# The last tile of a transformer block with adaptive LayerNorm: in halves of 256 tokens, with a last step in blocks of 128

## Chip, cores, metric

One core of a Trainium2 chip. The metric is the device time of one execution in microseconds; lower is better. PE is TensorE, PEld its weight loads, DVE is VectorE, ACT is ScalarE, POOL is GpSimd, SP is SyncE, which here only issues transfers.

## What is computed

```python
# x (64, 64, 256), c (64, 256): 64 sequences of 64 tokens, 256 features, 16 heads
ada = silu(c) @ W_ada + b_ada                      # 6 vectors of 256 for each sequence
h = ln(x) * (1 + scale_msa) + shift_msa
x = x + gate_msa * attention(h)                    # softmax attention, projection
h = ln(x) * (1 + scale_mlp) + shift_mlp
x = x + gate_mlp * (gelu(h @ W_fc1 + b_fc1) @ W_fc2 + b_fc2)     # 256 -> 1024 -> 256
scale, shift = split(act_quant(c) @ weight_quant(w_proj).T + b_proj, 2)
out = x * rsqrt(mean(x * x) + eps) * rms_weight * (1 + scale) + shift
```

## The kernel before

The 4096 tokens are worked on in 8 tiles of 512 tokens (`TILES` = 8, `TOK` = 512), in four blocks of 128 tokens each (`NS` = 4). The program is written out by hand for each engine, with semaphores; each engine runs `body(t, ...)` for turns t = 0 to 9. In turn t an engine does the attention of tile t, the second LayerNorm and the MLP of tile u = t - 1, and the end (gate, residual, final norm, store) of tile w = t - 2. Turns 2 to 6 are a loop. Turn 8 (`TILES`) has no attention left, only the LayerNorm and MLP of tile 7 and the end of tile 6; turn 9 has only the end of tile 7. So from turn 8 on the engines have nothing but one tile's chain, whose steps depend on each other.

The steps of turns 8 and 9, by engine and line:

- DVE `gated` (L1159) multiplies the two PSUM banks of the projection, `proj0` and `proj1` (256 tokens each), by the gate; POOL L1399 adds the residual and so makes `x1`.
- DVE `statistics` (L942 to L953), POOL `power` (L1294, the power -0.5), DVE `normalised` for two blocks (L985) and ACT for the two others (L767) make `hn`; PE transposes it into two banks (L462), each with all 512 tokens of half the features. DVE `columns` (L959) multiplies by the scale, POOL `shift_columns` (L1301) adds the shift, ACT `rounded` (L832) rounds to the fp32r type, and DVE `remainder` (L968) takes the difference, since every product is made of three (high times high, high times low, low times high).
- PE `fc1` (L477): 8 groups of 128 hidden features, 6 matmuls of 512 columns each, in the two `gb` banks. ACT `gelu` reads each bank twice (L815, L817), DVE `rest` (L1096) takes the difference.
- PE `fc2_0` (L507, tokens 0 to 255) and `fc2_1` (L477, tokens 256 to 511): 48 matmuls of 256 columns each, in the two `tb` banks. `fc2_1` of a tile is issued at the start of the turn after; in the turns of the loop it lies between other work, and in turn 9 it is all that PE does.
- The end of a tile, for 256 tokens at a time: DVE `rows_in` (L973) adds the bias, POOL `gate_and_add` (L1310, L1312), ACT `squares` (L760), POOL `mean_square` (L1342, L1294), DVE `scale_rows` (L1130), POOL `shift_rows` (L1349), and SP stores (L376). The per-token vectors for it, `vec2`, are read from DRAM by SP (L439), 2 transfers of 768 KB for each tile.

PSUM has eight banks: two `gb` and two `tb`, given out in turn by the class `Ring`, and four in `lg`, which hold the attention's logits. Turns 8 and 9 do not use `lg`. Each engine executes its instructions in their order, so one that waits holds up all behind it.

## Time and profile before

| | |
|---|---|
| median of 3 runs | 475.99 us (473.65 to 476.19) |
| the profiled execution, its time | 475.37 us |
| its span (first to last instruction) | 473.6 us |
| PE busy | 416.4 us (88% of the span) |
| DVE, ACT, POOL busy | 331.8, 263.4, 187.6 us |
| mean granted TensorE clock | 0.965 of full speed |

The time includes 1.8 us that lie outside the span. All stretches below are in microseconds from the span's start. The last projection ends near 421, so what is called the tail here runs from 421 to 473.6.

### The profile page before, as it was taken

Reading aid. Unit: us, or ns where it says so; the run is one execution under the profiler, and the core shown is the slowest. Engines: PE = TensorE matmul, PEld = TensorE weight load, DVE = VectorE, ACT = ScalarE, POOL = GpSimd, SP = SyncE. Lnnn points to the kernel's source line nnn. Section 1 sums busy time; section 2 is a strip of 40 time slices with the busy share of each in tenths; the row PEclk is TensorE's granted clock in tenths of the full one; section 3 lists DMA queues with packets and bytes.
Section 4 is the critical chain, followed back from the end, with each engine's and each line's share of the span. In section 5 each row is a group of like instructions: output and inputs, shape, how many; then the busy total and the mean of one; then the engine's idle time right before and its main releaser. Section 6 shows DMA issues by size and latency. Waiting matters only on the chain.

```text
span 473.6 us, 12762 instructions
## 1 busy us (share of the span) xinstructions
PE 416.4 (88%) x5236; PEld 340.4 (72%) x5236; DVE 331.8 (70%) x640; ACT 263.4 (56%) x425; POOL 187.6 (40%) x166
## 2 busy tenths in 40 slices
PE   3778766999999999999999999999999999895890
PEld 2557554788787878787877877787877787693690
DVE  3957896965688668966697668865896678357413
ACT  2236427682848563864477375846486438712830
POOL 3200434122645157243725273515633472128325
PEclk9899979899999999999999999999999999996896
DMA  8804036320310641038101721074104600520431
GB/s 254 273 3 108 1 113 136 88 49 18 74 46 24 158 92 44 6 103 160 44 0 44 174 50 44 22 156 90 44 22 113 132 3 1 137 46 0 105 74 44
DMA packets 25148, 36.69 MB, mean 77 GB/s; under 512 B 5920, under 2 KB 15584, under 8 KB 24864
## 3 DMA queue, kind: packets, MB, share of 16 engines
q1 hardware_dynamic: 23568, 35.49, 30.7%
q10 hardware_dynamic: 1552, 0.80, 0.8%
q8 instruction: 21, 0.34, 0.3%
q14 instruction: 7, 0.06, 0.0%
HBM read 31.50 MB, written 4.78 MB: 77 GB/s over the span
## 4 chain that ended last, share of the span: by engine, by line
PE 61%; ACT 15%; DVE 14%; issue 4%; POOL 4%; DMA 1%; POOLq 0%; SPq 0%; ACTq 0%; DVEq 0%
PE gb L477 32%; PE tb L477 9%; ACT pT L805 5%; PE gb L507 4%; PE lg L534 4%; PE lg L531 3%; PE tb L507 2%; ACT qk L789 2%; DVE v L1139 2%; PE lg L583 2%; DVE stage L1067 2%; PE gb L583 2%; ACT pT L760 1%; ACT qk L793 1%; DVE hn L1159 1%
## 5 line engine op out<-in xcount | busy, mean ns | idle before, releaser
L815 ACT ACTIVATE gT_hi<-gb,b1T 128x512 fp32r<-128x512 f32 x64 | 44.0, 688 | 50.8 <-PE gb L477 48.1
L477 PE MATMUL gb<-hT_hi,W_hi 128*128 128x512 f32 x128 | 56.0, 438 | 6.1 <-DVE hT_lo L968 3.7
L1294 POOL TENSOR_TENSOR rs<-ve,halves 128x4 f32<-128x4 f32 x16 | 18.5, 1158 | 101.9 <-DVE ve L953 101.9
L1399 POOL TENSOR_TENSOR x<-x_res,hn 128x512 f32<-128x512 f32 x16 | 20.7, 1315 | 79.9 <-DVE hn L1159 79.9
L1301 POOL TENSOR_TENSOR whole<-hS,mod 128x512 f32<-128x512 f32 x32 | 38.8, 1232 | 33.5 <-DVE hS L959 22.5
L477 PE MATMUL gb<-hT_hi,W_lo 128*128 128x512 f32 x128 | 52.0, 406 | 0.0
L477 PE MATMUL gb<-hT_lo,W_hi 128*128 128x512 f32 x128 | 51.9, 405 | 0.0
L1096 DVE TENSOR_TENSOR gT_lo<-whole,gT_hi 128x512 fp32r<-128x512 f32 x64 | 44.1, 708 | 8.9 <-ACT whole L817 8.9
L817 ACT ACTIVATE whole<-gb,b1T 128x512 f32<-128x512 f32 x64 | 43.6, 681 | 0.0
L1102 DVE TENSOR_REDUCE nmax<-lg 128x32 f32<-128x2048 f32 x16 | 36.6, 2287 | 7.9 <-PE lg L534 7.9
L477 PEld LDWEIGHTS gb<-hT_hi,W_hi 128*128 128x128 f32 x128 | 24.9, 195 | 20.6 <-ACT whole L817 9.4
L507 PE MATMUL tb<-W_hi,gT_hi 128*128 128x256 f32 x128 | 38.1, 298 | 0.0
L968 DVE TENSOR_TENSOR hT_lo<-whole,hT_hi 128x512 fp32r<-128x512 f32 x32 | 29.1, 946 | 12.3 <-ACT hT_hi L832 12.2
L1349 POOL TENSOR_TENSOR xo<-xo,vec 128x512 f32<-128x512 f32 x16 | 23.7, 1478 | 33.5 <-DVE xo L1130 33.5
L477 PE MATMUL tb<-W_hi,gT_hi 128*128 128x256 f32 x128 | 36.5, 285 | 0.0
L507 PE MATMUL tb<-W_lo,gT_hi 128*128 128x256 f32 x128 | 35.9, 280 | 0.0
L477 PE MATMUL tb<-W_lo,gT_hi 128*128 128x256 f32 x128 | 35.9, 280 | 0.0
L477 PE MATMUL tb<-W_hi,gT_lo 128*128 128x256 f32 x128 | 35.9, 280 | 0.0
L507 PE MATMUL tb<-W_hi,gT_lo 128*128 128x256 f32 x128 | 35.9, 280 | 0.0
L825 ACT COPY v<-gb 64x256 f32<-64x256 f32 x32 | 11.7, 366 | 42.3 <-PE gb L477 42.0
L805 ACT ACTIVATE pT<-lg 128x2048 f32<-128x2048 f32 x16 | 30.1, 1882 | 9.1 <-PE lg L531 9.0
L477 PE MATMUL gb<-hT_hi,Wqkv_hi 128*128 128x512 f32 x64 | 27.7, 433 | 7.1 <-DVE v L1139 2.3
(162 smaller groups left out, 1169.2 us busy)
## 6 DMA issues: line engine op xcount, KB each, us to landing
vec<-scr SPq DMA_DIRECT2D x16, 768.0 KB, 8.3
gate<-scr SPq DMA_DIRECT2D x16, 512.0 KB, 6.4
out_rows<-xo SPq DMA_DIRECT2D x16, 256.0 KB, 2.2
x_in<-in_x SPq DMA_DIRECT2D x7, 512.0 KB, 3.6
vec<-in_w_fc SPq DMA_DIRECT2D x2, 1024.0 KB, 9.7
stage<-in_w_qkv SPq DMA_DIRECT2D x1, 768.0 KB, 8.1
qk<-in_w_ada SPq DMA_DIRECT2D x1, 512.0 KB, 5.5
pT<-in_w_ada SPq DMA_DIRECT2D x2, 256.0 KB, 8.8
```

Source lines behind the costliest of these rows:

```text
L477: last = mm(dst, stationary(a, k), moving(b, k), start=(k == 0 and n == 0), stop=(k == chunks - 1 and n == len(PAIRS_HI_LO) - 1))
L507: last = mm(bank[:, s * D:(s + 1) * D], src[a][:, k, tok:tok + P], w[b][:, k, 0:D], start=(k == 0 and s == 0 and n == 0), stop=(k == chunk ...
L534: last = mm(lg[half, i, cols], qall[strip, c, tk], both, start=True, stop=True, skip_group_check=True)
L805: nc.scalar.activation(pT[:, c * NI:(c + 1) * NI, :], lg[:], ACT.Exp).then_inc(*logit.signal_emptied(f"sT{c}", t))
L815: nc.scalar.activation(gT[0][:, j, :], gemm.bank(n, t)[:], ACT.Gelu_apprx_tanh, bias=b1T[:, j:j + 1])
L817: nc.scalar.activation(whole[:, j % WHOLE, :], gemm.bank(n, t)[:], ACT.Gelu_apprx_tanh, bias=b1T[:, j:j + 1]).then_inc(*gemm.signal_emptie ...
L968: v.tensor_tensor(dst[1][:, c, :], hw[:, c, :], dst[0][:, c, :], ALU.subtract).then_inc(ready, 1)
L1096: v.tensor_tensor(gT[1][:, j, :], whole[:, j % WHOLE, :], gT[0][:, j, :], ALU.subtract).then_inc(g_ready, 1)
L1102: v.tensor_reduce(nmax[:, c, :, :], lg[:].rearrange("p i (b m) -> p i b m", b=NB), AX.X, ALU.max, negate=True).then_inc(*logit.signal_empt ...
L1301: g.tensor_tensor(hw[:, c, :].rearrange("p (b n) -> p b n", b=NB), hS[:, c, :].rearrange("p (b n) -> p b n", b=NB), mod[:, c, :].unsqueeze ...
L1349: g.tensor_tensor(xo[:, s, :], xo[:, s, :], vec2[:, s, 2, :], ALU.add).then_inc(y_ready, 1)
L1399: g.tensor_tensor(x1[:, s, :], x_res[:, s, :], o[:, s, :], ALU.add).then_inc(x1_ready, 1)
```

## The change

Turn 9 is gone, and turn 8 is written anew for every engine as `last_turn()`. What it does:

- The last tile's LayerNorm and MLP run in two halves of 256 tokens (`a` = 0, 1). The gate, the residual add, the statistics, the scale and the shift of a half are all on DVE, one after another; the two additions were on POOL. Each transposed bank holds one half's 256 tokens with all their features. ACT no longer normalises any block.
- `fc1` works on 256 tokens and puts two groups of hidden features into one bank. It uses the four banks of `lg`, filled twice. The matmuls have 256 columns in place of 512, so there are 96 of them in place of 48, and the Gelu has 32 instructions of 256 elements in place of 16 of 512.
- `fc2` runs in four blocks of 128 tokens, each with a bank of its own (two `tb`, two `gb`), 24 matmuls of 256 columns each. The number of matmuls is as before.
- The end of the last tile runs by block on DVE, with POOL only for the power: gate, add, (ACT squares), scale, shift, store. The product of bias and gate and the residual are added ahead, by two POOL instructions of 1024 elements, into `last_x`, which lies in `x_in`.
- The last tile's vectors have a place of their own (`last_vec`, in `qk`), and SP reads them as soon as PE has finished the logits `sT1` of the last tile. New semaphores serve all this.

```diff
-                    {-1: ("",), TILES: ("q", "k", "v", "den", "num", "proj")},
-                    ["k0", "q0", "aux", "k1", "q1", "bv", "v0", "v1", "den0", "num0", "proj0", "proj1"])
+                    {-1: ("",)},
+                    {0: ["k0", "q0", "aux", "k1", "q1", "bv", "v0", "v1", "den0", "num0", "proj0", "proj1"],
...
-                    {-1: ("fc", "max"), 0: ("fc",), 1: ("fc2_1",), TILES - 1: ("h1",), TILES: ("max", "h1")})
+                    {-1: ("fc", "max"), 0: ("fc",), 1: ("fc2_1",), TILES - 1: ("h1",)},
+                    {TILES: ["fc2_1", "rows0", "rows1"]})
...
+        half_names = [f"half{a}_{i}" for a in range(2) for i in range(NI)]
+        halves_ring = Ring([lg[:, i, :] for i in range(NI)], [sem(f"half_filled{i}") for i in range(NI)],
+                           [sem(f"half_emptied{i}") for i in range(NI)], [], {}, {TILES: half_names})
...
-            body(TILES + 1, attn=False, mlp=False, late=True, more=False)
...
+            def last_turn():
+                sp.wait_ge(hT2_ready, LAST * KC)
+                sp.dma_start(mod2[:], mods(LAST, 4)).then_inc(mod2_in, 16)
+                sp.wait_ge(*logit.filled("sT1", LAST))
+                for h in range(2):
+                    sp.dma_start(last_vec[h * SEQ:(h + 1) * SEQ, :, :, :],
+                                 row(scr_v, LAST)[h, :, 2:5, :].partition_broadcast(SEQ)).then_inc(last_vec_in, 16)
+                store(LAST - 1, 0)
+                store(LAST - 1, 1)
+                for s in range(NS):
+                    sp.wait_ge(block_y, s + 1)
+                    sp.dma_start(row(out_v, LAST)[:, s, :], last_x[:, s, :]).then_inc(block_stored, 16)
...
+                def half_columns(a):
+                    pe.wait_ge(last_hT2, a + 1)
+                    for i in range(NI):
+                        n = f"half{a}_{i}"
+                        wait(pe, *halves_ring.free(n, t))
+                        for x in range(2):
+                            col = (2 * i + x) * P
+                            last = product(halves_ring.bank(n, t)[:, half_cols(x)],
+                                           lambda s, k: W1[s][:, k, col:col + P],
+                                           lambda s, k: hT2[s][:, k, half_cols(a)], KC)
+                        last.then_inc(*halves_ring.signal_filled(n, t))
...
+                def block_rows(s):
+                    ring = misc if s < 2 else gemm
+                    n = f"rows{s}"
+                    wait(pe, *ring.free(n, t))
+                    for i in range(NI):
+                        pe.wait_ge(g_half, s // 2 * NI + i + 1)
+                        for k in (2 * i, 2 * i + 1):
+                            for m, (a, b) in enumerate(PAIRS_HI_LO):
+                                last = mm(ring.bank(n, t)[:, 0:D], gT[a][:, k, s * P:(s + 1) * P], W2[b][:, k, :],
+                                          start=(k == 0 and m == 0), stop=(k == FC - 1 and m == len(PAIRS_HI_LO) - 1))
+                    last.then_inc(*ring.signal_filled(n, t))
...
+                def last_turn():
+                    rows_out(misc, "fc2_1", t, gT, W2, 0, FC)
+                    half_features(0)
+                    half_features(1)
+                    wait(pe, *logit.emptied("pv", LAST))
+                    half_columns(0)
+                    half_columns(1)
+                    for s in range(NS):
+                        block_rows(s)
...
+                def half_rounded(a):
+                    act.wait_ge(last_shifted, a + 1)
+                    nc.scalar.copy(hT2[0][:, :, half_cols(a)], stage[:, a, :].rearrange("p (c n) -> p c n", c=KC)
+                                   ).then_inc(last_hi, 1)
...
+                def half_gelu(a):
+                    for i in range(NI):
+                        n = f"half{a}_{i}"
+                        if a == 1:
+                            act.wait_ge(g_half, i + 1)
+                        act.wait_ge(*halves_ring.filled(n, t))
+                        for x in range(2):
+                            j = 2 * i + x
+                            nc.scalar.activation(gT[0][:, j, half_cols(a)], halves_ring.bank(n, t)[:, half_cols(x)],
+                                                 ACT.Gelu_apprx_tanh, bias=b1T[:, j:j + 1])
+                            last = nc.scalar.activation(whole[:, i, half_cols(x)],
+                                                        halves_ring.bank(n, t)[:, half_cols(x)],
+                                                        ACT.Gelu_apprx_tanh, bias=b1T[:, j:j + 1])
+                        last.then_inc(*halves_ring.signal_emptied(n, t))
...
+                def last_turn():
+                    squares(w, 0)
+                    half_rounded(0)
+                    half_rounded(1)
+                    half_gelu(0)
+                    squares(w, 1)
+                    half_gelu(1)
+                    for s in range(NS):
+                        act.wait_ge(block_x2, s + 1)
+                        nc.scalar.activation(hn[:, s, :], last_x[:, s, :], ACT.Square, scale=float(D) ** -0.5,
+                                             accum_out=ssq[:, s:s + 1]).then_inc(block_ssq, 1)
...
+                def half_gated(a):
+                    n, s = f"proj{a}", half_rows(a)
+                    dve.wait_ge(*gemm.filled(n, LAST))
+                    v.tensor_tensor(o[:, s, :], gemm.bank(n, LAST)[:].rearrange("p (s f) -> p s f", s=2),
+                                    gate1[:, s, 1, :], ALU.mult).then_inc(*gemm.signal_emptied(n, LAST))
+                    dve.wait_ge(*gemm.emptied(n, LAST))
+                    return last_link(v.tensor_tensor(x1[:, s, :], x_res[:, s, :], o[:, s, :], ALU.add))
+                def half_normalised(a):
+                    dve.wait_ge(last_rstd, a + 1)
+                    for s in (2 * a, 2 * a + 1):
+                        v.tensor_scalar(hn[:, s, :], x1[:, s, :], mv2[:, s, 0:1], rs2[:, s:s + 1], ALU.subtract,
+                                        ALU.mult).then_inc(hn2_ready, 1)
+                def half_modulated(a):
+                    n, b = f"h2_{a}", slice(a * NB // 2, (a + 1) * NB // 2)
+                    def vectors(first):
+                        return mod2[:, first:first + KC, b].unsqueeze(3).broadcast_to([P, KC, NB // 2, SEQ])
+                    dve.wait_ge(*gemm.filled(n, t))
+                    v.tensor_tensor(half_view(hS[:, a, :]), half_view(gemm.bank(n, t)[:]), vectors(KC), ALU.mult
+                                    ).then_inc(*gemm.signal_emptied(n, t))
+                    dve.wait_ge(*gemm.emptied(n, t))
+                    v.tensor_tensor(half_view(stage[:, a, :]), half_view(hS[:, a, :]), vectors(0), ALU.add
+                                    ).then_inc(last_shifted, 1)
+                def half_remainder(a):
+                    dve.wait_ge(last_hi, a + 1)
+                    v.tensor_tensor(hT2[1][:, :, half_cols(a)], stage[:, a, :].rearrange("p (c n) -> p c n", c=KC),
+                                    hT2[0][:, :, half_cols(a)], ALU.subtract).then_inc(last_hT2, 1)
+                def half_rest(a, i):
+                    dve.wait_ge(*halves_ring.emptied(f"half{a}_{i}", t))
+                    v.tensor_tensor(gT[1][:, 2 * i:2 * i + 2, half_cols(a)],
+                                    whole[:, i, :].rearrange("p (x n) -> p x n", x=2),
+                                    gT[0][:, 2 * i:2 * i + 2, half_cols(a)], ALU.subtract).then_inc(g_half, 1)
+                def block_added(s):
+                    ring, n = (misc if s < 2 else gemm), f"rows{s}"
+                    if s == 0:
+                        dve.wait_ge(last_base, 1)
+                    dve.wait_ge(*ring.filled(n, t))
+                    v.tensor_tensor(mlp_rows[:, s, :], ring.bank(n, t)[:, 0:D], last_vec[:, s, 0, :], ALU.mult
+                                    ).then_inc(*ring.signal_emptied(n, t))
+                    dve.wait_ge(*ring.emptied(n, t))
+                    v.tensor_tensor(last_x[:, s, :], last_x[:, s, :], mlp_rows[:, s, :], ALU.add
+                                    ).then_inc(block_x2, 1)
+                def block_scaled(s):
+                    dve.wait_ge(block_rms, s + 1)
+                    done = last_link(v.scalar_tensor_tensor(last_x[:, s, :], last_x[:, s, :], rms[:, s:s + 1],
+                                                            last_vec[:, s, 1, :], ALU.mult, ALU.mult))
+                    dve.wait_ge(last_step, done)
+                    v.tensor_tensor(last_x[:, s, :], last_x[:, s, :], last_vec[:, s, 2, :], ALU.add
+                                    ).then_inc(block_y, 1)
...
+                def last_turn():
+                    dve.wait_ge(gate1_in, TILES * 32)
+                    dve.wait_ge(x_res_ready, TILES)
+                    dve.wait_ge(x1_kept, LAST)
+                    dve.wait_ge(last_step, half_gated(0))
+                    half_statistics(0)
+                    second = half_gated(1)
+                    half_normalised(0)
+                    dve.wait_ge(last_step, second)
+                    half_statistics(1)
+                    dve.wait_ge(mod2_in, TILES * 16)
+                    half_modulated(0)
+                    half_normalised(1)
+                    half_remainder(0)
+                    half_modulated(1)
+                    rows_in(misc, "fc2_1", t, b2, mlp_rows[:, 2:4, :])
+                    half_remainder(1)
+                    scale_rows(w, 0)
+                    half_rest(0, 0)
+                    half_rest(0, 1)
+                    half_rest(0, 2)
+                    half_rest(0, 3)
+                    half_rest(1, 0)
+                    scale_rows(w, 1)
+                    half_rest(1, 1)
+                    half_rest(1, 2)
+                    half_rest(1, 3)
+                    block_added(0)
+                    for s in range(1, NS):
+                        block_added(s)
+                        block_scaled(s - 1)
+                    block_scaled(NS - 1)
...
+                def last_turn():
+                    pool.wait_ge(vec2_in, LAST * 32)
+                    pool.wait_ge(x1_kept, LAST)
+                    gate_and_add(0, w, misc.emptied("fc2_0", u), mlp_rows, vec2[:, :, 0, :], mlp_gated, xo, xo,
+                                 x2_ready)
+                    half_power(0)
+                    mean_square(w, 0)
+                    half_power(1)
+                    gate_and_add(1, w, misc.emptied("fc2_1", t), mlp_rows, vec2[:, :, 0, :], mlp_gated, xo, xo,
+                                 x2_ready)
+                    shift_rows(w, 0)
+                    pool.wait_ge(last_vec_in, 32)
+                    pool.wait_ge(x_res_ready, TILES)
+                    g.tensor_tensor(last_x[:], last_vec[:, :, 0, :], b2[:].unsqueeze(1).broadcast_to([P, NS, D]),
+                                    ALU.mult).then_inc(last_bias, 1)
+                    pool.wait_ge(last_bias, 1)
+                    g.tensor_tensor(last_x[:], last_x[:], x1[:], ALU.add).then_inc(last_base, 1)
+                    mean_square(w, 1)
+                    shift_rows(w, 1)
+                    for s in range(NS):
+                        block_power(s)
```

`half_rows(a)` is blocks 2a and 2a + 1, `half_cols(a)` the 256 tokens of half a. `half_features(a)` is four transposes; `half_statistics(a)` is L942 to L953 for two blocks; `half_power(a)` is one `power` of 128x2; `block_power(s)` adds epsilon to one column (128x1) and takes the power of it.

How the order of instructions moves, at three places. First DVE from the last product of attention on, before (`hn` here is the gated projection at L1159 and the normalised rows at L985; `pT` is `fc2_1` of tile 6 with its bias):

```order
243 L1159 TENSOR_TENSOR hn<-gb,gate 128x512 x2
244 L942 BN_STATS st<-x 128x6 x4
245 L946 MEMSET waited 128x1
246 L948 BN_AGGR mv<-st 128x2 x4
247 L952 TENSOR_SCALAR nm<-mv 128x4
248 L953 TENSOR_SCALAR ve<-mv 128x4
249 L985 TENSOR_SCALAR hn<-x,mv,rs 128x256 x2
250 L959 TENSOR_TENSOR hS<-gb,mod 128x512 x2
251 L973 TENSOR_TENSOR pT<-tb,b 128x512
252 L968 TENSOR_TENSOR hT_lo<-whole,hT_hi 128x512 x2
253 L1130 SCALAR_TENSOR_TENSOR xo<-xo,rms,vec 128x256 x2
```

And the same place of the changed kernel, up to the first half's last step:

```order
243 L1369 TENSOR_TENSOR hn<-gb,gate 128x512
244 L1372 TENSOR_TENSOR x<-x_res,hn 128x512
245 L1377 BN_STATS st<-x 128x6 x2
246 L1379 MEMSET waited 128x1
247 L1381 BN_AGGR mv<-st 128x2 x2
248 L1383 TENSOR_SCALAR ve<-mv 128x2
249 L1369 TENSOR_TENSOR hn<-gb,gate 128x512
250 L1372 TENSOR_TENSOR x<-x_res,hn 128x512
251 L1390 TENSOR_SCALAR hn<-x,mv,rs 128x256 x2
...
256 L1401 TENSOR_TENSOR hS<-gb,mod 128x512
257 L1404 TENSOR_TENSOR stage<-hS,mod 128x512
259 L1410 TENSOR_TENSOR hT_lo<-stage,hT_hi 128x2x256
```

The first half's `remainder` (L1410) now comes before the second half's columns, and the statistics of the first half before the second half's gate.

Second, POOL in the last turn of the changed kernel, from `gate_and_add` for the first 256 tokens of tile 6 on (L1548 is the power, L1596 the added epsilon, L1603 the added shift):

```order
72 L1564 TENSOR_TENSOR pT<-pT,vec 128x512
73 L1566 TENSOR_TENSOR xo<-xo,pT 128x512
74 L1548 TENSOR_TENSOR rs<-ve,halves 128x2
75 L1596 TENSOR_TENSOR msq<-ssq,epss 128x2
76 L1548 TENSOR_TENSOR rms<-msq,halves 128x2
77 L1548 TENSOR_TENSOR rs<-ve,halves 128x2
78 L1564 TENSOR_TENSOR pT<-pT,vec 128x512
79 L1566 TENSOR_TENSOR xo<-xo,pT 128x512
80 L1603 TENSOR_TENSOR xo<-xo,vec 128x512
81 L1634 TENSOR_TENSOR x_in<-qk,b 128x1024
82 L1637 TENSOR_TENSOR x_in<-x_in,x 128x1024
83 L1596 TENSOR_TENSOR msq<-ssq,epss 128x2
```

POOL's `gate_and_add` of tile 6 now stands ahead of the power for the last tile's LayerNorm, where it stood behind it, and the two instructions of 1024 elements stand ahead of the second mean square of tile 6.

Third, the end of the program. POOL before, for the last 256 tokens:

```order
89 L1310 TENSOR_TENSOR pT<-pT,vec 128x512
90 L1312 TENSOR_TENSOR xo<-xo,pT 128x512
91 L1342 TENSOR_TENSOR msq<-ssq,epss 128x2
92 L1294 TENSOR_TENSOR rms<-msq,halves 128x2
93 L1349 TENSOR_TENSOR xo<-xo,vec 128x512 x2
```

DVE in the changed kernel, for the last two blocks of 128 tokens:

```order
278 L1426 TENSOR_TENSOR pT<-gb,qk 128x256
279 L1429 TENSOR_TENSOR x_in<-x_in,pT 128x256
280 L1435 SCALAR_TENSOR_TENSOR x_in<-x_in,rms,qk 128x256
281 L1438 TENSOR_TENSOR x_in<-x_in,qk 128x256
282 L1435 SCALAR_TENSOR_TENSOR x_in<-x_in,rms,qk 128x256
283 L1438 TENSOR_TENSOR x_in<-x_in,qk 128x256
```

The gate, the addition and the shift of the last tokens have gone from POOL, at 512 elements, to DVE, at 256.

## Rows read from the trace of the kernel before

**Rows 1.** Chain that ended last, 421 to 440: start us, us, what.

```profile
421.23 0.70 DVE hn L1159
...
422.09 2.54 POOL x L1399 x2
...
424.65 1.41 DVE st L942 x4
...
426.83 1.03 POOL rs L1294
...
429.63 0.67 PE gb L462 x4
...
438.85 1.28 ACT L815
```

**Rows 2.** Timeline of PE: start, us, line, names, shape, count [idle before <-releaser].

```profile
434.75 0.76 PE L477 MATMUL gb<-hT_hi,W_hi 128*128 128x512 f32 x1 [3.70 <-DVE hT_lo L968]
...
439.57 0.63 PE L477 MATMUL gb<-hT_hi,W_lo 128*128 128x512 f32 x1
441.46 0.50 PE L477 MATMUL gb<-hT_hi,W_hi 128*128 128x512 f32 x1 [1.26 <-ACT whole L817]
...
450.47 0.28 PE L507 MATMUL tb<-W_hi,gT_hi 128*128 128x256 f32 x1
```

**Rows 3.** The chain that ended last, from 462 on.

```profile
462.06 0.70 DVE pT L973
...
462.83 1.45 POOL pT L1310
...
465.71 0.42 ACT pT L760
...
466.69 0.20 POOL msq L1342
...
466.96 0.71 POOL rms L1294
```

**Rows 4.** Windows: granted clock is the number after POOL busy.

```profile
427.00:428.00 1.00, 0.45 (x4) 0.24 (x3) 0.12 (x1) 0.00 (x0) 0.92 (x2) 1.00 0.00 0
...
430.00:431.00 1.00, 1.00 (x7) 0.65 (x5) 0.61 (x1) 0.20 (x1) 0.76 (x1) 0.62 0.00 0
...
440.00:441.00 1.00, 0.20 (x1) 0.00 (x0) 0.00 (x0) 0.99 (x3) 1.00 (x1) 0.76 0.00 0
```

**Rows 5.** Timeline of SP's queue.

```profile
407.94 1.27 SPq L439 DMA_DIRECT2D vec<-scr  x2
...
470.95 0.38 SPq L376 DMA_DIRECT2D out_rows<-xo  x1
```

**Rows 6.** Timeline of DVE: instructions with and without POOL beside them.

```profile
348.07 1.38 DVE L985 TENSOR_SCALAR hn<-x_in,mv,rs 128x256 f32<-128x256 f32 x4
...
435.25 2.93 DVE L1130 SCALAR_TENSOR_TENSOR xo<-xo,rms,vec 128x256 f32<-128x256 f32 x2 [0.60 <-POOL rms L1294]
...
442.05 0.87 DVE L1130 SCALAR_TENSOR_TENSOR xo<-xo,rms,vec 128x256 f32<-128x256 f32 x2
```

**Rows 7.** Timeline of POOL, beside the slower row of group 6.

```profile
435.19 1.28 POOL L1310 TENSOR_TENSOR pT<-pT,vec 128x512 f32<-128x512 f32 x1
```

**Rows 8.** Timeline of PE, a gap in turn 0.

```profile
49.67 0.65 PE L591 MATMUL lg<-pT,v 128*32 128x64 f32 x31 [2.04 <-issue]
```

**Rows 9.** Windows, two stretches of turn 1.

```profile
82.00:83.00 1.00, 0.64 (x2) 0.57 (x3) 0.90 (x6) 0.64 (x1) 0.00 (x0) 0.55 0.00 0
...
85.00:86.00 1.00, 1.00 (x5) 0.74 (x4) 0.86 (x5) 0.70 (x2) 0.00 (x0) 0.75 0.00 0
```

**Rows 10.** Timeline of ACT: two Gelu instructions, one behind the other.

```profile
440.14 0.69 ACT L815 ACTIVATE gT_hi<-gb,b1T 128x512 fp32r<-128x512 f32 x1
440.73 0.68 ACT L817 ACTIVATE whole<-gb,b1T 128x512 f32<-128x512 f32 x1
```

**Rows 11.** DMA issues of the page: KB each, median us from issue to landing.

```profile
vec<-scr SPq DMA_DIRECT2D x16, 768.0 KB, 8.3
```

101 lines of the change are left out of this document (81 added, 20 removed).

## The prediction, on record before the changed kernel ran

> **What bounds the kernel now.** I read the chain of waits first, from the last projection (421) to the end (473.6), then the timelines of that stretch engine by engine, since only there does the change act: the turns up to 7 keep their instructions, except that the last projection's gate and residual move into the new turn. The tail is 52 us of one chain in three parts.
>
> The first part runs from 421.2 to 434.75 [rows 1, 2]. The reader sees DVE and POOL hand 512 tokens to and fro: gate 0.70, residual add 2.54, statistics from 424.65, the power 1.03, two normalised blocks, transposes 0.67, scale, shift, rounding, remainder. PE has only `fc2_1` of tile 6 (48 matmuls) in this time and then idles.
>
> The second part is PE's, from 434.75 to 462.04. The 96 matmuls of `fc2` from 450.47 to the DVE step at 462.06 make 0.1207 a matmul of 256 columns [rows 2, 3]. The 48 of `fc1`, with 512 columns, are worth 96 of these, so the work is 192 x 0.1207 = 23.2. The other 4.1 of the 27.3 are two losses. The first 12 of `fc1` took from 434.75 to 440.20 (439.57 + 0.63), 5.45 for 2.9 of work, because the granted clock fell from full to half within 430 to 431 and rose again within 440 to 441 [rows 2, 4]: 2.5 lost. Then PE stood still for 1.26 until ACT had emptied a bank [rows 2]: ACT was late, since it did the squares of tile 6, which POOL brought late, and loaded the Gelu's table at 438.85 [rows 1].
>
> The third part, 462.04 to 473.6, is 11.6: bias, gate and residual on POOL, squares, mean square, scale, shift, all for 256 tokens, and the last store, issued at 470.95, 2.65 before the span's end [rows 3, 5].
>
> **The change, part by part.** The start of `fc1`. The first projection bank is ready where it was; DVE's gate starts at 421.2. Gate 0.70; the residual add on DVE has no row, I bound it by 0.70 (the gate, 512 elements from PSUM) and 0.87 (512 elements in two instructions of 256) [rows 1, 6] and take 0.7; statistics of two blocks half of 1.41, plus 0.5 for the small steps; so 423.9. The power is one of 128x2, 0.71 [rows 3]: 424.7. POOL's `gate_and_add` of tile 6 stands ahead of it, two instructions of about 1.28 [rows 7]; the `fc2_0` that it needs is issued ahead of the projection, so it can start before 421.2 and is through by 423.8 at the latest. DVE meanwhile gates and adds the second half (1.4) and normalises the first: 0.35 a block where POOL is quiet, from the four in 1.38 [rows 6], so 426.1. If POOL is not quiet it is 427.1. Neither shows, since PE is in `fc2_1` until 427.45 [rows 4]. So the new chain waits for PE, with about 1 us to spare. Transposes 0.67 [rows 1] to 428.15, scale 0.70 and shift 0.7 on DVE with a hand-over between, 429.7; rounding 0.65 on ACT, 430.35, in which DVE normalises the second half (0.7); remainder 0.7; PE starts at 431.2 instead of 434.75. **3.55 won.** What left the path is POOL's add of 2.54, POOL's shift, and half of each of the other steps.
>
> PE's stretch. The work stays 23.2 (as many columns; the weight loads are those of `fc2`'s matmuls, which have the same 0.1207). The Gelu wait should go: four banks instead of two, so PE never waits for the first half, and the second half's banks are needed 5.8 later. The low clock: PE now idles from 427.45 to 431.2 but for two groups of transposes, at most 2.4 in one piece. A gap of 2.04 in turn 0 left the clock at full [rows 8]; in turn 1 the clock fell within 82 to 83 and was back within 85 to 86, about 3.1 of half clock after PE had started again, which costs 1.5 [rows 9]. The ends are 0 and the 2.5 of before; I take 1.5, as the gap is nearest to those of turn 1. PE ends at 431.2 + 23.2 + 1.5 = 455.9. **Of the 4.1 lost, 2.6 are won.**
>
> Does ACT keep up? The second half's rounding ends near 433.3, the table load (1.28) near 434.6. Then 32 Gelus, the two squares (0.98 from 465.71 to 466.69) and one remainder (0.7). A Gelu of 512 elements follows the one before after 0.59 [rows 10]; a square of 256 takes 0.42, 0.49 with its sum [rows 3]. I take 0.42 for 256: 13.4, so the last remainder is there at 449.7. PE needs it for the last quarter of block 2, at 431.2 + 11.6 + 1.5 + 5.8 + 2.2 = 452.3. **Nothing lost** up to 0.50 a Gelu; at 0.59 (no saving at all) it comes at 455.2, and the end 2.9 later.
>
> The end. After PE's last matmul, all for 128 tokens: gate 0.45 and add 0.45 on DVE (half of 0.87, bound below by half of 0.70), square 0.49, epsilon 0.20, power of one column 0.55 (from 0.71 for two and 1.03 for four; at most 0.71), scale 0.44, shift 0.45, and eight hand-overs of 0.05 to 0.07, 0.45: 3.5 [rows 1, 3, 6]. DVE has 1.95 of work for a block and PE sends one every 2.9, so no queue builds up. The store is issued at 459.4. I leave its 2.65 as it is [rows 5]: end at 462.05, 6.15 behind PE where it was 11.55. **5.4 won.** The page "DMA: Bandwidth & Descriptors" of the Trainium skill (Anatomy of one DMA) gives a fixed 2.0 us and the bytes over 436 GB/s; by an estimate from it half the bytes save 0.3, and the end would be at 461.75. The trace's 2.65 for 256 KB agrees with that form (2.0 + 0.6).
>
> **Sum:** 3.55 + 2.6 + 5.4 = 11.55. The profiled execution took 475.37, so 463.8; it lies 0.6 under the median of 475.99, from which the sum gives 464.4.
>
> What I cost at nothing. The added passes of DVE, by the idle time it has beside PE's stretch. POOL's two instructions of 1024 elements (2.5 each, as the two of 512 in [rows 1]): they end near 443.6, and block 0 needs them at 447. The new vectors' transfer, 2 x 768 KB behind the pair issued at 407.94: 8.3 each pair [rows 5, 11], so landed near 426 and needed at 438.
>
> **The rivals.**
>
> *DVE and POOL in each other's way.* DVE's two `scale_rows` took 2.93 while POOL worked on 512 elements, and 0.87 alone [rows 6, 7]. In the new turn the second `scale_rows` stands ahead of three remainders and waits for POOL's mean square, which is behind both long instructions. Undisturbed it is ready at 444.5. If POOL loses the time of the four remainders beside it and 1.0 in the power (3.8), and `scale_rows` takes 2.93, then 448.3 + 2.9 + 2.1 = 453.3 for the last remainder against 452.3: 1.0 lost, 465.4. If it doubles POOL's 2 x 2.5 as well, 5 more, near 469. The page "SBUF — State Buffer" of the Trainium skill (Who interferes with whom) says that a DVE instruction with two SBUF inputs and a GpSimd instruction that reads SBUF exclude each other for a whole instruction; the slower row agrees with it. Chance 0.10.
>
> *The new transfer delays the old.* If the vectors of tiles 6 and 7 share the queue evenly, tile 6's land near 425 instead of 417. POOL's `gate_and_add`, now ahead of the power, ends at 428, the power at 428.8, the first rows at 429.5: transposes 2.0 to 2.7 late, and more half clock. 467.5. Against it: the old pair is issued first. Chance 0.10.
>
> *ACT bounds the middle*, at over 0.50 a Gelu: up to 467.3. Chance 0.08.
>
> *The change keeps only half of it*, by further waits between the short steps (PE for `g_half`, DVE's order): 468 to 471. Chance 0.10.
>
> *Slower.* One mechanism: the two long POOL instructions wait for the new vectors; behind them on POOL is tile 6's mean square, for it DVE's `scale_rows`, behind that three remainders, and for those PE. If the vectors land after 443.5 instead of 426, each further us is one us of time, and from 455 on the kernel is slower than before. A landing 45 us after its issue against the 8.3 of the profile's page: chance 0.03.
>
> **How the numbers follow.** The forecast holds with 0.59: its own range is 462 (clock never down, 1.5 and the store's 0.3, some of the spread of the runs) to 466 (half clock as before, 1.0, a slower small step here and there). The range over all, 461.3 to 469.0, takes in ACT, POOL and the delayed transfer and leaves out the upper half of the fourth rival and the last. Changes under 0.5% (2.4 us) can't be told from none here; only the last rival and the worst of the fourth get there: faster 0.94, same 0.02, slower 0.04.
>
> **What would show it.** First matmul of the lg banks at 431.2, not before 433 if POOL is late. No gap of PE over 0.3 between it and 456. Granted clock back at full by 435. Gelu instructions of 256 at 0.42 or less from start to start. The last store issued 3.5 behind PE's last matmul. Wrong if PE waits for `g_half` in block 2, if POOL's first power ends after 426, or if the first Gelu comes after 436.

## The result and the profile after

The changed kernel takes **461.4 us** (median of 4 runs, 460.5 to 462.1) against 476.1 (473.7 to 477.3) for the kernel before on the same chip: ratio **0.969**, 95% interval 0.966 to 0.972. Forecast were 464.4 and a range of 461.3 to 469.0, so the time lies 3.0 under the forecast and only just inside the range. Its profiled execution took 460.53, with a span of 458.7.

For the comparison I use one measure that is free of what lies ahead of the change, the **tail**: from DVE's first gate of the last projection (`hn<-gb,gate`, at 421.23 before [rows 1] and at 419.00 after) to the end of the span. Before it is 473.6 − 421.23 = 52.4 us, after 458.7 − 419.0 = **39.7**. So the change won 12.7 in the tail, where the prediction's sum was 11.55. The other 2.2 of the difference between the two profiles lie ahead of the tail; experiment 10 comes back to them.

The chain of waits after, from the last turn's first work on:

```profile
419.56 5.63 PE tb L532 x48
...
427.86 0.90 PE gb L736 x4
428.76 12.93 PE lg L532 x96
441.69 5.69 PE tb L762 x48
447.38 5.71 PE gb L762 x48
...
453.12 0.43 DVE pT L1426
...
453.57 0.44 DVE x_in L1429
...
454.03 0.42 ACT hn L1009
...
455.56 0.49 DVE x_in L1435
...
456.08 0.43 DVE x_in L1438
```

It answers to [rows 1, 2, 3]. POOL's 2.54 for the residual add and its 1.03 for the power are gone from it. From 428.7 to 453.1 it is PE alone, without a hole: the table load and the Gelus, on the chain before, are off it. Behind PE stand 3.4 us of short steps and then the store, where 11.6 stood before. The only wait of PE from 427 on is the one for the second half's rows, ahead of the transposes at 427.86; there is none behind it.

Windows after, with the columns of [rows 4] (the granted clock is the number behind POOL's busy time):

```profile
428.00:429.00 1.00, 1.00 (x5) 0.71 (x5) 0.74 (x2) 0.00 (x0) 0.00 (x0) 0.57 0.00 0
429.00:430.00 1.00, 1.00 (x6) 1.00 (x6) 0.97 (x2) 0.00 (x0) 0.00 (x0) 0.50 0.06 16
...
432.00:433.00 1.00, 1.00 (x10) 1.00 (x9) 1.00 (x2) 0.99 (x4) 0.92 (x2) 1.00 0.00 0
```

The half clock (1.2 GHz) falls into the first columns again, from 428 to 432, as it did from 430 to 441 before [rows 4]. The chain's 12.93 for 96 matmuls are 1.3 more than the 11.6 of 96 at the full clock: the low clock cost 1.3, where 1.5 was predicted.

ACT's timeline after, the table load, the first two and the last two Gelus:

```profile
430.88 1.28 ACT L992 ACT_TABLE_LOAD   x1
432.18 0.48 ACT L992 ACTIVATE gT_hi<-lg,b1T 128x256 fp32r<-128x256 f32 x1
432.55 0.47 ACT L994 ACTIVATE whole<-lg,b1T 128x256 f32<-128x256 f32 x1
...
443.70 0.70 ACT L992 ACTIVATE gT_hi<-lg,b1T 128x256 fp32r<-128x256 f32 x1
444.05 0.71 ACT L994 ACTIVATE whole<-lg,b1T 128x256 f32<-128x256 f32 x1
```

One reads the starts here, not the durations: from start to start it is 0.36 the whole way, while the recorded duration grows from 0.48 to 0.71. Predicted were 0.42. Of 512 elements it was 0.59 [rows 10], so half the elements cost 0.6 of the time.

DVE's timeline after, and POOL's beside it:

```profile
427.84 0.69 DVE L1410 TENSOR_TENSOR hT_lo<-stage,hT_hi 128x512 fp32r<-128x512 f32 x1
...
430.90 1.83 DVE L1410 TENSOR_TENSOR hT_lo<-stage,hT_hi 128x512 fp32r<-128x512 f32 x1
...
434.48 8.64 DVE L1416 TENSOR_TENSOR gT_lo<-whole,gT_hi 128x512 fp32r<-128x512 f32 x5
...
444.52 2.98 DVE L1416 TENSOR_TENSOR gT_lo<-whole,gT_hi 128x512 fp32r<-128x512 f32 x3
```

```profile
430.89 1.29 POOL L1564 TENSOR_TENSOR pT<-pT,vec 128x512 f32<-128x512 f32 x1 [4.85 <-DVE pT L1113]
...
434.64 1.68 POOL L1603 TENSOR_TENSOR xo<-xo,vec 128x512 f32<-128x512 f32 x1 [0.76 <-DVE xo L1270]
436.27 2.89 POOL L1634 TENSOR_TENSOR x_in<-qk,b 128x1024 f32<-128x1024 f32 x1
439.24 2.73 POOL L1637 TENSOR_TENSOR x_in<-x_in,x 128x1024 f32<-128x1024 f32 x1
```

The row of five hides how they differ. In shorter windows they stand one by one (the first and the fifth take 0.68):

```profile
435.24 1.63 DVE L1416 TENSOR_TENSOR gT_lo<-whole,gT_hi 128x512 fp32r<-128x512 f32 x1
436.79 2.92 DVE L1416 TENSOR_TENSOR gT_lo<-whole,gT_hi 128x512 fp32r<-128x512 f32 x1
439.63 2.89 DVE L1416 TENSOR_TENSOR gT_lo<-whole,gT_hi 128x512 fp32r<-128x512 f32 x1
```

The same instruction of DVE takes 0.69 alone, 1.83 beside POOL's of 1.29, 1.63 beside its shift and 2.9 beside each of its two long ones. Both of these remainders end 0.55 behind the end of POOL's instruction (439.71 for 439.16, 442.52 for 441.97): they stood until it was done. This is the collision that the prediction priced as a rival, but it is mostly DVE that pays: POOL's long pair lost 0.85 (2.89 and 2.73 for the 2.43 and 2.34 of experiment 9), DVE's five remainders 5.2. PE did not wait for it. The last remainder ends at 447.5, and PE comes to block 2 at 447.38 and needs it only for its last quarter, 2 us later. The fourth, the last one of the first half, had less to spare: it ended at 442.52, and PE needed it for the last quarter of block 0, near 443.8.

### The profile page after: what moved, and what is told of

Same layout as the page of the kernel before. It is cut to its first block, busy times and chain, and to the rows that moved or that the text cites. A ratio compares the mean times of both kernels' runs of the same rounds, so it can differ in the third digit from the quotient of the medians.

```text
span 458.7 us, 12890 instructions
## 1 busy us (share of the span) xinstructions
PE 412.6 (90%) x5284; PEld 341.0 (74%) x5284; DVE 340.8 (74%) x657; ACT 263.2 (57%) x438; POOL 182.4 (40%) x162
## 4 chain that ended last, share of the span: by engine, by line
PE 63%; DVE 16%; ACT 14%; issue 4%; DMA 1%; POOL 1%; SPq 0%; POOLq 0%; ACTq 0%; DVEq 0%
PE gb L532 29%; PE tb L532 9%; ACT pT L909 5%; PE gb L562 4%; PE lg L589 4%; PE lg L586 3%; PE lg L532 3%; ACT qk L893 2%; DVE v L1279 2%; PE lg L638 2%; PE gb L638 2%; DVE stage L1207 2%; DMA x_in<-in_x 1%; ACT L1043 1%; PE gb L762 1%
## 5 line engine op out<-in xcount | busy, mean ns | idle before, releaser
L919 ACT ACTIVATE gT_hi<-gb,b1T 128x512 fp32r<-128x512 f32 x56 | 38.6, 689 | 49.3 <-PE gb L532 46.9
L1548 POOL TENSOR_TENSOR rs<-ve,halves 128x4 f32<-128x4 f32 (+1 forms) x17 | 18.8, 1108 | 100.4 <-DVE ve L1093 97.5
L532 PE MATMUL gb<-hT_hi,W_hi 128*128 128x512 f32 x112 | 48.1, 429 | 1.1 <-issue 1.0
L532 PE MATMUL gb<-hT_lo,W_hi 128*128 128x512 f32 x112 | 45.3, 404 | 0.0
L532 PE MATMUL gb<-hT_hi,W_lo 128*128 128x512 f32 x112 | 44.8, 400 | 0.0
L1236 DVE TENSOR_TENSOR gT_lo<-whole,gT_hi 128x512 fp32r<-128x512 f32 x56 | 38.4, 709 | 0.7 <-ACT whole L921 0.7
L1603 POOL TENSOR_TENSOR xo<-xo,vec 128x512 f32<-128x512 f32 x14 | 21.6, 1543 | 34.5 <-DVE xo L1270 34.5
L562 PE MATMUL tb<-W_hi,gT_hi 128*128 128x256 f32 x112 | 33.6, 300 | 0.0
L532 PE MATMUL tb<-W_hi,gT_hi 128*128 128x256 f32 x112 | 32.1, 286 | 0.0
L586 PEld LDWEIGHTS lg<-qk 32*128 32x128 f32 x1024 | 31.4, 187 | 0.3
L532 PE MATMUL tb<-W_lo,gT_hi 128*128 128x256 f32 x112 | 31.4, 281 | 0.0
L532 PE MATMUL tb<-W_hi,gT_lo 128*128 128x256 f32 x112 | 31.4, 281 | 0.0
L562 PE MATMUL tb<-W_lo,gT_hi 128*128 128x256 f32 x112 | 31.4, 280 | 0.0
L562 PE MATMUL tb<-W_hi,gT_lo 128*128 128x256 f32 x112 | 31.3, 280 | 0.0
```

What stands on the lines that cost most here:

```text
L532: last = mm(dst, stationary(a, k), moving(b, k), start=(k == 0 and n == 0), stop=(k == chunks - 1 and n == len(PAIRS_HI_LO) - 1))
L562: last = mm(bank[:, s * D:(s + 1) * D], src[a][:, k, tok:tok + P], w[b][:, k, 0:D], start=(k == 0 and s == 0 and n == 0), stop=(k == chunk ...
L586: last = mm(lg[:, i, tk], both, qall[strip, c, tk], start=False, stop=True, skip_group_check=True)
L919: nc.scalar.activation(gT[0][:, j, :], gemm.bank(n, t)[:], ACT.Gelu_apprx_tanh, bias=b1T[:, j:j + 1])
L1236: v.tensor_tensor(gT[1][:, j, :], whole[:, j % WHOLE, :], gT[0][:, j, :], ALU.subtract).then_inc(g_ready, 1)
L1548: g.tensor_tensor(dst, src, halves[:, 0:src.shape[1]], ALU.pow).then_inc(ready, 1)
```

## The experiments

Each profile is read by its tail. "PE's end" is the end of its last matmul, counted from the first gate as the tail is.

| kernel | time, median (range) | ratio to before, 95% | tail | PE's end |
|---|---|---|---|---|
| before | 476.1 (473.7 to 477.3) | 1 | 52.4 | 40.8 |
| after | 461.4 (460.5 to 462.1) | 0.969 (0.966 to 0.972) | 39.7 | 34.1 |
| 1 before, PE kept busy | 476.3 (474.4 to 479.5) | 0.998 (0.995 to 1.000) | 53.8 | 42.3 |
| 2 before, squares behind Gelus | 474.3 (472.2 to 475.2) | 0.997 (0.993 to 1.001) | 50.9 | 39.3 |
| 3 before, both | 472.8 (469.5 to 474.5) | 0.993 (0.989 to 0.997) | 49.6 | 37.4 |
| 4 after, PE kept busy | 462.5 (460.3 to 464.6) | 0.969 (0.965 to 0.973) | 38.7 | 32.8 |
| 5 after, columns wait for both halves | 467.5 (465.2 to 471.1) | 0.977 (0.972 to 0.982) | 43.5 | 37.9 |
| 6 after, residual add on POOL | 464.3 (462.6 to 465.9) | 0.973 (0.967 to 0.979) | 40.0 | 34.3 |
| 7 after, end in 256 tokens | 466.4 (465.2 to 467.3) | 0.979 (0.973 to 0.985) | 42.0 | 34.2 |
| 8 after, 16 Gelus more | 466.8 (465.2 to 467.8) | 0.979 (0.973 to 0.985) | 42.6 | 36.1 |
| 9 after, vectors issued late | 473.1 (471.1 to 475.7) | 0.990 (0.987 to 0.994) | 48.7 | 43.1 |
| 10 after, again | 462.5 (462.0 to 464.6) | 0.974 (0.968 to 0.980) | 40.0 | 34.4 |
| 11 after, woven | 463.1 (460.4 to 466.7) | 0.973 (0.968 to 0.978) | 40.2 | 34.2 |
| 12 after, woven, POOL's order changed | 463.4 (462.1 to 464.8) | 0.975 (0.969 to 0.981) | 39.4 | 32.9 |

The ratios come from several sessions and chips (the medians of the kernel before in them lie between 476.1 and 478.3), and part of their scatter lies ahead of the tail.

### Was the half clock a loss of the kernel before? (1, 2, 3, 4)

The prediction split the 4.1 us that PE lost before into 2.5 of half clock and 1.26 of waiting for ACT [rows 2], as if each had its own price. Experiment 1 takes the half clock away with dummy matmuls into an idle bank:

```diff
+                    if not attn:
+                        wait(pe, *logit.emptied("pv", u))
+                        keep_busy(16)
                     pe.wait_ge(hn2_ready, (u + 1) * NS)
                     to_features(gemm, "h2_0", t, hn)
                     to_features(gemm, "h2_1", t, hn)
+                    if not attn:
+                        keep_busy(28)
```

> The kernel before, with 16 matmuls of 256 columns ahead of the last tile's transposes and 28 behind them, so that PE is busy until its first layer starts (their result is not used). The prediction counted 2.5 us of half clock as a loss of its own: by that theory the tail goes from 52.4 to 49.9 us. Rival: ACT was late (its first Gelu started at 440.14, behind squares and table load), so the two groups done early at full clock only wait longer for it, and the tail stays within 0.3 us of 52.4; the change could then win back 4.1 us of PE's stretch only because ACT's start moved too.

Measured: the tail is 1.4 us *longer*. ACT's and PE's timelines of this kernel, and two of its windows:

```profile
437.89 1.28 ACT L825 ACT_TABLE_LOAD   x1
439.19 0.69 ACT L825 ACTIVATE gT_hi<-gb,b1T 128x512 fp32r<-128x512 f32 x1
```

```profile
436.41 0.39 PE L477 MATMUL gb<-hT_hi,W_lo 128*128 128x512 f32 x1
440.50 0.51 PE L477 MATMUL gb<-hT_hi,W_hi 128*128 128x512 f32 x1 [3.70 <-ACT whole L827]
```

```profile
441.00:442.00 1.00, 1.00 (x5) 0.81 (x4) 1.00 (x4) 0.61 (x2) 0.00 (x0) 0.68 0.78 262
444.00:445.00 1.00, 1.00 (x5) 0.77 (x4) 0.69 (x1) 0.05 (x1) 0.00 (x0) 0.61 0.37 124
```

PE did its first 12 matmuls at the full clock, in 3.0 us, and was through 3.7 us before the first Gelus were. The first Gelu started 18.98 behind the first gate, as before (18.91): the half clock had not been what made it late. The clock was still full through the 3.7 us of waiting. It fell once PE had taken up work again at 440.50, and was at half from 441.4 to 444.8: the other 36 matmuls took 10.71, where before they took 9.16 (6.09 + 3.07, chain of waits). That is where the 1.4 went. So the 2.5 us of half clock had lain beside ACT's own lateness, and the 1.26 was only what stuck out.

Experiment 2 removes ACT's lateness instead: the squares of tile 6 go behind the first two banks' Gelus.

```diff
-                if late and not attn:
-                    squares(w, 1)
                 if mlp:
                     gelu(fc1_names[0:2])
+                if late and not attn:
+                    squares(w, 1)
```

> The kernel before, with ScalarE's squares of the second half moved behind the Gelus of the first two fc1 banks. Theory (TensorE's 1.26 us of waiting for Gelu came from ScalarE's own order, squares and then the table, not from TensorE's half clock): the first Gelu starts when its bank is there, the wait of 1.26 us goes, and the tail is 51.1 us against 52.37 before. Rival (prediction: the half clock costs 2.5 us by itself and the wait follows from it): the first Gelu starts no earlier than about 438.9, and the tail stays within 0.3 us of 52.4.

The tail is 50.9, 1.4 less. The first Gelu starts 16.5 behind the gate, when its bank is there, and PE's wait for ACT is 0.3 now, but the first 12 matmuls still take 4.9 (chain of waits) where at the full clock they took 3.0 (experiment 1). Experiment 3 has both edits:

> The same with the dummy matmuls that kept TensorE's clock full in the run before. Theory (the half clock and the late Gelu lie side by side, so that either alone taken away gives little and both together give their sum): the tail is 48.6 to 49.3 us, 3 to 3.8 less than before, where the dummies alone gave +1.4 and the move alone gives -1.3. Rival (each has its own price whatever the other does): the two single results add up, a tail of 52.3 to 52.6 us.

PE's end is 3.4 earlier than before (37.4 for 40.8), where the single edits gave +1.5 and −1.5: they don't add up, as the theory said. But the tail falls by 2.8 only, just outside the 3 to 3.8 expected. POOL's timeline shows why:

```profile
453.80 1.29 POOL L1320 TENSOR_TENSOR pT<-pT,vec 128x512 f32<-128x512 f32 x1 [10.86 <-DMA vec<-scr]
```

Behind the faster PE the next wait showed: tile 7's vectors, issued behind a store of tile 6 and on the chain with 9.70 us, come too late for the third part. The changed kernel issues them ahead of those stores.

Experiment 4, the changed kernel with 16 dummy matmuls between the two halves' transposes:

```diff
                     half_features(0)
+                    wait(pe, *logit.emptied("pv", LAST))
+                    keep_busy(16)
                     half_features(1)
-                    wait(pe, *logit.emptied("pv", LAST))
```

> The changed kernel with 16 matmuls of 256 columns put into PE's idle stretch between the two groups of transposes (their result is not used). Theory: the half clock of 428.4 to 431.5 comes from that idle stretch and costs 1.3 us on PE's path, so with it filled the granted clock stays full and the tail goes from 39.7 to 38.4 us. Rival: PE's later work hides the slow start (it would wait for the Gelu anyway), and the tail stays at 39.7; or the clock falls all the same.

The tail is 1.0 less and PE's end 1.3 earlier: with the Gelu wait gone, the low clock has a price of its own. The 0.3 between the two is DVE's: in the changed kernel it still waited 0.7 for PE ahead of the last block, here it comes to that block without a wait. The windows show the full clock throughout:

```profile
427.00:430.00 3.00, 2.60 (x21) 2.16 (x20) 2.91 (x6) 0.62 (x1) 0.00 (x0) 1.00 0.00 0
430.00:433.00 3.00, 3.00 (x28) 3.00 (x27) 2.88 (x4) 2.15 (x3) 1.45 (x2) 1.00 0.00 0
```

Its median is not below that of the kernel after (462.5 and 461.4): 1 us doesn't stand out of the spread ahead of the tail.

### What the halves and the moved add brought (5, 6)

```diff
-                    pe.wait_ge(last_hT2, a + 1)
+                    pe.wait_ge(last_hT2, 2)
```

> The changed kernel, but PE starts the first half's columns only when both halves' rows are ready. Measure: the tail, from DVE's first gate of the last projection to the end of the span (52.4 us before, 39.7 us in the changed kernel). Theory: the overlap of PE's first half with the preparation of the second is what brings the start forward; the second half's remainder ended at 432.7 and PE started at 428.7, so the tail grows by 4.0 us plus 0.2 to 1.2 of longer half clock: 44 to 45 us, time about 466. Rival: the gain of the front comes from shorter hand-overs on DVE and not from the halves; then PE's later start is absorbed, as ACT and DVE were behind PE anyway, and the tail grows by under 1.5 us.

The tail is 3.8 longer. PE's list of waits names the place:

```profile
PE lg L532 <- DVE hT_lo L1410: 3.0, 1, 3.0
```

The start of the columns moves from 9.7 to 12.6 behind the first gate, and 0.9 more goes in the clock, which is at half for 6.8 us here and for 3.4 in the changed kernel. The tail of 43.5 is under the 44 to 45 expected, which took the second remainder at the 1.83 that it has beside POOL in the changed kernel; here it takes 0.69 (437.45), and POOL's instruction of the same start takes the 1.83. To start PE on half the tokens is the larger part of what the first part won.

Experiment 6 puts the residual add of both halves back on POOL, ahead of the power:

```diff
-                    return last_link(v.tensor_tensor(x1[:, s, :], x_res[:, s, :], o[:, s, :], ALU.add))
...
+                    for a in range(2):
+                        s = half_rows(a)
+                        pool.wait_ge(*gemm.emptied(f"proj{a}", LAST))
+                        g.tensor_tensor(x1[:, s, :], x_res[:, s, :], o[:, s, :], ALU.add).then_inc(last_x1, 1)
                     half_power(0)
```

DVE now gates both halves one behind the other and takes the statistics when POOL's first add is done.

> The changed kernel with the residual add of both halves back on POOL (2 x 1.3 us behind tile 6's gate and add). Theory: the first half's rows were ready 1.1 us before PE ended the second layer of tile 6, and POOL's way adds 0.6 to 1.0 us, so nothing changes: tail 39.7 within 0.3 us. Moving that add to DVE bought nothing by itself. Rival: POOL's add was the 2.5 us on the path, and bringing it back costs 1.3 us or more.

The tail is 40.0, within 0.3 of after, as the theory had it. POOL works the two adds off by 426.4 (2.55 for both, from 423.88), 3.8 behind the first gate, and PE is still busy with `fc2_1` of tile 6: in halves, the move to DVE is worth nothing. The prediction had counted POOL's 2.54 among what left the path; it was on the path only because all 512 tokens waited for it.

### The end by 128 tokens (7)

```diff
-                    for s in range(NS):
-                        block_rows(s)
+                    for s in range(2):
+                        block_rows(s)
```

with bank, gate, addition, shift and store for 256 tokens each; square and scale stay one instruction for each 128.

> The changed kernel with the last step by 256 tokens in place of 128 (two banks, all on DVE as now, vectors and sums of its own as now). By the prediction's terms gate and add grow by 0.25 each, one more square 0.49, the power 0.15, one more scale 0.44, the shift 0.25, the store 0 to 0.3: 1.8 to 2.1 us on the tail, 41.6 us. The rest of the 5.9 us won behind PE is then POOL's part. Rival: the end is set by the blocks' hand-overs, and with fewer of them the tail is the same or shorter.

The tail is 2.25 longer, a little over the upper end; PE ends where it did, within 0.1, and nearly all of the difference stands behind it (7.8 for 5.6). The end of the chain:

```profile
455.68 0.70 DVE pT L1430
...
457.64 0.41 ACT hn L1013 x2
...
459.12 0.89 DVE x_in L1441 x2
...
460.03 0.69 DVE x_in L1445
```

Each DVE step is 0.70 for 0.43, two squares and two scales stand for one, and the last store takes 2.7 behind the last instruction for 2.2. So 2.1 of the 5.9 us that the end won come from the finer blocks. The other 3.8 belong to what both forms share: gate, addition and shift on DVE, and the bias and the residual taken ahead. No run parts these.

### How far ACT and the new vectors were from biting (8, 9)

```diff
+                            nc.scalar.activation(gate1[:, k % 4, k // 4, :] if k < 8 else
+                                                 (x_res if k < 12 else x_two)[:, k % 4, :],
+                                                 halves_ring.bank(n, t)[:, half_cols(x)],
+                                                 ACT.Gelu_apprx_tanh, bias=b1T[:, j:j + 1])
```

(with `k = a * FC + j`: 16 more Gelus, into buffers that are read no more.)

> The changed kernel with a third Gelu of 256 elements for each of the 16 pairs, into a buffer that nobody reads: 16 more instructions at 0.357 us, 5.7 us more of ACT. The prediction bounds ACT at 0.50 a Gelu for 32, which is 4.6 us more than the 0.357 measured: by it 1.1 us are lost, tail 40.8 us. By the changed kernel's trace the last remainder ended at 447.4 and PE needs the last quarter of block 2 at 449.5, so 2.1 to spare and 3.6 lost: tail 43.3 us. Rival: ACT is not on the way at all and the tail stays at 39.7.

The tail is 2.9 longer, between the two figures and nearer the trace's. 16 x 0.357 = 5.7 us of added work cost 2.9, so ACT had 2.8 to spare. PE's end is 2.0 later; the other 0.9 is DVE's, which comes to block 0 at 32.1 behind the gate, where it was 28.4. PE's list of waits:

```profile
PE gb L762 <- DVE gT_lo L1421: 0.8, 1, 0.8
PE lg L532 <- ACT whole L999: 0.4, 1, 0.4
```

Experiment 9 issues the vectors of tile 7 behind a store of tile 6:

```diff
+                store(LAST - 1, 0)
                 for h in range(2):
                     sp.dma_start(last_vec[h * SEQ:(h + 1) * SEQ, :, :, :],
                                  row(scr_v, LAST)[h, :, 2:5, :].partition_broadcast(SEQ)).then_inc(last_vec_in, 16)
-                store(LAST - 1, 0)
```

> The changed kernel, with the transfer of the last tile's vectors issued only behind the first store of tile 6, at about 436.4 instead of 410 (in the changed kernel's trace), so landing near 444.7. This is the rival 'slower', brought about. By the prediction the cover ends at 443.5 on the clock of the kernel before, 441.3 here: 3.4 us lost. By the changed kernel's trace POOL's first long instruction started at 436.3 and the chain behind it has 2.1 us to spare, so 444.7 - 438.4 = 6.3, less 0.8 as POOL and DVE are then less in each other's way: 5.5 us lost, tail 45 us. Rival: the chain behind the vectors is not what sets the rests' time, tail under 41 us.

The tail is 9.0 longer, much more than expected, since that store waits for tile 6's first `scale_rows` and for POOL's shift behind it (436.45 to 438.13): issue at 438.63, landing at 448.73. POOL's and DVE's timelines:

```profile
448.80 2.43 POOL L1634 TENSOR_TENSOR x_in<-qk,b 128x1024 f32<-128x1024 f32 x1 [10.67 <-DMA qk<-scr]
451.31 2.34 POOL L1637 TENSOR_TENSOR x_in<-x_in,x 128x1024 f32<-128x1024 f32 x1
```

```profile
442.33 0.69 DVE L1416 TENSOR_TENSOR gT_lo<-whole,gT_hi 128x512 fp32r<-128x512 f32 x1 [1.56 <-ACT whole L994]
454.62 0.88 DVE L1270 SCALAR_TENSOR_TENSOR xo<-xo,rms,vec 128x256 f32<-128x256 f32 x2 [11.59 <-POOL rms L1548]
```

The queue is the one that the slower rival described: POOL's long pair waits, behind it tile 6's mean square, behind that `scale_rows`, the remainders and PE, which waits 5.7 and loses the rest to the clock. The mechanism is real; in the changed kernel the vectors were there in time (landed by 423.5, first read at 436.27). The rows have a second use: with POOL still, DVE's remainders take 0.69 and, with DVE still, POOL's long instructions 2.43 and 2.34. Another pair of rows shows that it isn't always DVE that pays. It is the pair that stood at 430.89 and 430.90 in the changed kernel, with 1.29 for POOL and 1.83 for DVE:

```profile
432.81 0.69 DVE L1410 TENSOR_TENSOR hT_lo<-stage,hT_hi 128x512 fp32r<-128x512 f32 x1
432.81 1.84 POOL L1564 TENSOR_TENSOR pT<-pT,vec 128x512 f32<-128x512 f32 x1 [4.63 <-DVE pT L1113]
```

### Does more interleaving help, and the repeat (10, 11, 12)

Experiment 11 is meant to be faster: the first half's transposes inside `fc2_1` of tile 6, the second half's behind the first bank of columns, the statistics in two pieces, the rounding of the second half behind the first four Gelus.

```diff
...
+                    wait(pe, *logit.emptied("pv", LAST))
+                    half_columns(0, range(0, 1))
                     half_features(1)
-                    wait(pe, *logit.emptied("pv", LAST))
-                    half_columns(0)
+                    half_columns(0, range(1, NI))
                     half_columns(1)
```

> A version meant to be faster than the changed kernel: the first half's transposes stand in the middle of tile 6's 48 matmuls, the second half's behind the first bank of columns, the second half's mean and variance behind the first half's columns on DVE, and its rounding behind ACT's first four Gelus. PE then idles only 1.9 us ahead of the first transposes. Theory: PE's columns start 1.0 us earlier and the clock stays full (1.3): tail 37.4 us, time about 2.3 us under the changed kernel. Rival: something that the second half needs is late (its columns wait, or ACT's rounding holds up the Gelus), and it gains under 1 us.

It isn't: tail 40.2. The columns start 0.8 earlier (8.9 behind the gate) and at the full clock, some 2.1 together, but PE then waits, by its list of waits:

```profile
PE tb L762 <- DVE gT_lo L1432: 1.6, 1, 1.6
```

DVE's five remainders take 8.62 here, beside POOL's 2.88 and 2.72. The wait is for the fourth. In the changed kernel it ended 1.3 ahead of PE's need, in experiment 4 at 443.10 for a matmul that starts at 443.16, so nothing was left; here PE is still earlier and waits. Experiment 12 lets POOL take tile 6's mean square ahead of the long pair, which moves the pair back:

```diff
+                    mean_square(w, 1)
                     pool.wait_ge(last_vec_in, 32)
...
-                    mean_square(w, 1)
```

> The woven order of the run before (first transposes inside the last third of fc2, statistics split, rounding behind the first four Gelus), and GpSimd's mean of squares of the second half now ahead of its two long last_x instructions instead of between or behind them. Theory (the two engines in each other's way take the woven order's gain): VectorE's five remainders of the first half then run mostly alone, 0.7 us each instead of 1.7, TensorE's wait of 1.6 us in front of the first half's low columns goes, and the tail (first gate of the last projection to the end of the span) is 38.1 to 38.4 us, against 39.70 in the changed kernel. Rival: the two long instructions only move the collision, to the remainders of the second half or to the rounding of the first; then TensorE waits at another place and the tail is 39.2 or more.

Theory and rival each get half. PE's wait shrinks from 1.6 to 0.3 and its end comes at 32.9, 1.2 ahead of after: as the theory said. But the tail is 39.4, above the rival's 39.2. The chain that ended last:

```profile
438.42 3.51 DVE gT_lo L1432 x4
441.93 3.28 DVE xo L1278 x2
...
446.98 2.98 DVE gT_lo L1432 x3
449.95 0.34 DVE pT L1442
```

PE isn't on it from the first remainders on: **DVE has become the bound.** The collision has moved from the remainders to the second `scale_rows`, as DVE's timeline shows beside POOL's long pair (441.27 to 446.77):

```profile
441.85 5.20 DVE L1278 SCALAR_TENSOR_TENSOR xo<-xo,rms,vec 128x256 f32<-128x256 f32 x2
```

It takes 5.20 for 0.88 alone. So DVE comes to block 0 at 449.9, behind the last remainders, 28.8 behind the gate (28.4 in the changed kernel), although PE is 1.2 ahead, and its fixed order of short steps carries that on: the end stands 6.5 behind PE for 5.6. The tail gains 0.3 on after and 0.7 on its repeat, and the median (463.4 in the same session as the repeat's 462.5) shows nothing of it. I know of no kernel here that is measurably faster than the changed one.

> The changed kernel once more, untouched. Tail 39.7 us within 0.3 us if the tail is what the change sets; the first gate may start anywhere between 418.4 and 422.6 us, as it has in the other profiles, if what lies before the tail is spread by the clock and not by the change. If the first gate is at 419.0 again within 0.3 us, some of the 2.2 us gained ahead of the tail is the change's own.

Experiment 10: tail 40.0, 0.3 off the first profile (PE's end 0.3 later, the first gate at 420.28). So the tail repeats within 0.3, and the start of it moves: over all 14 profiles the first gate lay between 418.4 and 425.7, for the kernels built on before between 419.4 and 422.1. The 2.2 us of the first pair of profiles had arisen by 86 us, in work that the change doesn't touch, and the windows of 21 to 25 of both, before first, differ in the clock:

```profile
21.00:25.00 4.00, 3.47 (x9) 2.31 (x8) 3.42 (x10) 1.94 (x3) 0.00 (x0) 0.62 0.22 52
```

```profile
21.00:25.00 4.00, 3.09 (x73) 2.30 (x72) 3.50 (x11) 2.03 (x3) 0.00 (x0) 1.00 0.17 32
```

The first gate of the repeat fell 1.3 away from the first profile's, and the half clock in that stretch goes with no kernel: it is in 3 of the 4 profiles of kernels built on before and in 4 of the 10 of kernels built on after. Both speak for the clock's spread as the source. That all of the 2 us are such spread isn't shown: the medians' difference (14.7, and 14.2 in the repeat's session) exceeds the tails' (12.7, 12.4) by some 2 both times, and no run here tells why.

## Why the prediction was right, point by point

**The sum.** 11.55 predicted, 12.7 measured in the tail; the rest of the 14.7 is the 2 us above. The 1.1 that the tail won beyond the sum is 0.3 in the first part, 0.3 in PE's stretch and 0.5 in the end. The 2 us ahead of the tail stand in no term of the prediction, and they are what brought the time to the edge of its range. The forecast's mechanism came true, and no rival's loss came.

**First part, 3.55 won.** Measured from the gate, the columns start at 9.7, predicted 10.0 (431.2 − 421.23): 3.8 won. What carries it is the half (experiment 5: 3.8 with its clock). The step that named POOL's add of 2.54 as a saving of its own was wrong in its anatomy: put back, it costs at most 0.3 (experiment 6). DVE's first add took 1.14 beside POOL's instruction of 419.01, over the 0.87 that the prediction gave as its bound, and 0.69 alone; the time that the chain had to spare ahead of PE covered it.

**PE's stretch, 2.6 won of 4.1 lost.** 24.4 measured (34.1 − 9.7) for 24.7 predicted, with 1.3 of half clock for 1.5 and no wait for Gelu. The total was right, and the step behind it was not: "2.5 lost" by half clock and then 1.26 by ACT are not two prices. In the kernel before, the first of them alone is worth nothing (experiment 1 lost 1.4 by removing it), the second alone 1.5, both 3.4. The change removed both conditions at once, and so the double count did no harm: that was luck. Had the change been only "keep the clock up", the same arithmetic would have promised 2.5 and got −1.4. The two losses also add up to 3.8 only; the rest is `fc1`'s own pace with 512 columns, 9.16 for 36 matmuls at the full clock, where 72 of `fc2`'s 256 columns are worth 8.7.

**ACT keeps up.** Right, with 0.36 for the 0.42 taken. The last remainder was foreseen 28.5 behind the gate (449.7 − 421.23) and ended 28.5 behind it, by two errors that cancel, which is luck: ACT is faster and DVE slower than assumed.

**The end, 5.4 won.** 5.6 behind PE for 6.15: 5.9 won. The short steps took 3.4 for 3.5. "No queue builds up" was wrong: DVE came to block 0 at 447.42, 2.9 behind PE, had caught up by the last block and waited 0.7 for PE there, so nothing showed. The term that was off is the store, left at the 2.65 of 256 KB and measured at 2.2 (458.7 − 456.51) for 128 KB. The page "DMA: Bandwidth & Descriptors" of the Trainium skill (Anatomy of one DMA) gave 0.3 less for half the bytes, by an estimate from its figures, which it states for transfers that GpSimd issues; SP issues these. The trace has 0.45 less, and 0.5 less in experiment 7's pair: the right direction, a little short.

**Costed at nothing.** The vectors of tile 6 weren't late (POOL began tile 6's `gate_and_add` right behind DVE, at 417.64), those of tile 7 neither. DVE's added passes were free, but not by the idle time alone: they ran at less than half speed beside POOL. The rival had the collision right and the payer wrong: it let POOL lose 3.8, but the long pair and the power behind it (1.03 for 0.71) lost 1.2, and DVE's five remainders 5.2. The page "SBUF — State Buffer" of the Trainium skill (Who interferes with whom) says that such instructions of DVE and GpSimd exclude each other; the trace agrees, with remainders that end 0.55 behind the POOL instruction that they stood beside (439.71 for 439.16, 442.52 for 441.97). The rival's condition, a last remainder behind PE's need, wasn't met in the changed kernel, by about 2 us (it ends at 447.5; PE needs it 2.1 behind 447.38). But that was not the nearest place: in experiment 11 the same collision bit two blocks earlier, in block 0, at the first half's remainders, where the changed kernel had 1.3 to spare.

## What to carry to other kernels

Two losses that stand one behind the other in a timeline can be two views of one: follow each back to what released it, and price them together, since the later engine (ACT here) can cover the whole of the first (PE's clock). Starting the bound engine on half the data was worth 3.8 us at the end of this program, where nothing else fills the wait; which engine does the residual add mattered far less there than how many tokens the step waits for. When it works, the next bound is close: here, of 1.2 us of further gain on PE, DVE, slowed by POOL, took all but 0.3. And look at a collision row by row: a mean of 1.7 was made of 0.7, 1.6 and 2.9.

## What the runs showed of the hardware

- ACT's Gelu of 128x256 follows the one before after 0.36 us while its recorded duration grows from 0.48 to 0.71 over 32 of them: durations on a back-to-back engine overlap, and only the starts tell its speed.
- DVE's remainder of 128x512 (two inputs in SBUF) takes 0.69 with POOL still, 1.6 to 1.8 beside a two-input POOL instruction of 512 elements and 2.9 beside one of 1024; POOL's of 1024 elements takes 2.43 and 2.34 with DVE still and 2.89 and 2.73 beside it. Which of the two pays isn't fixed: remainder and POOL's multiplication of 512, started together, took 1.83 and 1.29 in the changed kernel, and 0.69 and 1.84 in experiments 9 and 10.
- The granted clock fell to 1.2 GHz behind waits of PE of 2.2 us (after, ahead of 427.86) and of 3.7 us (experiment 1), 0.3 and 0.9 us after PE had taken up work again, and it was back 3.7 and 4.3 us into the renewed work. With the dummies of experiments 3 and 4, PE stood still for 0.7 and 0.3 us at most ahead of the columns, and the clock stayed at 2.4 GHz.
- POOL's power of one column takes 0.55 (0.70 once, beside DVE), of two 0.70; [rows 1] have 1.03 for four.
